# A graph-network layer with residual and layer norm: VectorE takes four weight copies, W1l goes ahead of the last piece of x

**Profiler page.** How to read it: one execution, slowest core, us unless ns; L and a number is a source line. 1 busy time by engine, 2 the same in 40 slices (tenths; PEclk the granted TensorE clock), 3 DMA queues, 4 the chain that set the end, 5 groups by cost and what they waited for, 6 DMA issues and landing times.

```text
span 529.4 us, 6738 instructions
## 1 busy us (share of the span) xinstructions
PE 503.7 (95%) x2619; PEld 286.0 (54%) x2619; DVE 256.6 (48%) x567; ACT 166.7 (31%) x312; POOL 47.1 (9%) x40
## 2 busy tenths in 40 slices
PE   3888789999999999999999999999999999999995
PEld 3554455445544544554445444545966666666665
DVE  4775666647754865576465344301142264233232
ACT  2357743432243334334423332211233032111111
POOL 5601103001200400030001000100000000000000
PEclk9989999999999999999999999999999999999999
DMA  6581181018231200210030003000549623211111
GB/s 161 109 196 27 34 341 69 0 31 297 58 152 45 71 0 21 75 31 1 23 94 1 0 19 81 19 10 25 142 128 334 238 75 90 59 50 43 55 39 40
DMA packets 23711, 43.45 MB, mean 82 GB/s; under 512 B 3280, under 2 KB 20810, under 8 KB 22907
## 3 DMA queue, kind: packets, MB, share of 16 engines
q1 hardware_dynamic: 21713, 41.53, 26.5%
q0 software_dynamic: 896, 0.90, 0.8%
q10 hardware_dynamic: 1066, 0.53, 0.3%
HBM read 24.85 MB, written 18.10 MB: 81 GB/s over the span
## 4 chain that ended last, share of the span: by engine, by line
PE 86%; DMA 6%; DVE 3%; ACT 3%; issue 1%; SPq 1%; POOL 0%; ACTq 0%; DVEq 0%
PE bank L1199 85%; DMA counts<-in_L_gnn_W1l 3%; DMA work<-z_rows 1%; ACT parts L1077 1%; DMA counts<-in_dst,counts 1%; ACT counts L1084 1%; DVE work L779 1%; DMA counts<-in_dst 1%; SPq L464 1%; DVE counts L801 1%; DVE parts L786 1%; DMA work<-in_src,chunk_index 0%; ACT counts L1062 0%; PE bank L1363 0%; ACT counts L1070 0%
## 5 line engine op out<-in xcount | busy, mean ns | idle before, releaser
L1199 PE MATMUL bank<-counts 128*128 128x500 f32 (+3 forms) x450 | 188.7, 551 | 4.1 <-ACT counts L1070 2.9
L1199 PE MATMUL bank<-counts,parts 125*128 125x500 f16 (+1 forms) x700 | 144.9, 351 | 1.3 <-ACT counts L1084 1.3
L779 DVE TENSOR_TENSOR work<-work 128x1024 f16<-128x1024 f16 (+4 forms) x164 | 108.5, 708 | 68.9 <-PE bank L1199 68.9
L1199 PE MATMUL bank<-parts,counts 125*125 125x512 f16 (+1 forms) x650 | 135.6, 371 | 0.9 <-DVE parts L786 0.9
L1084 ACT CAST counts<-bank 128x500 f16<-128x500 f32 (+1 forms) x157 | 89.5, 576 | 126.6 <-PE bank L1199 126.5
L1199 PEld LDWEIGHTS bank<-parts,counts 125*125 125x125 f16 x650 | 87.3, 136 | 49.2 <-DVE parts L786 1.8
L1199 PEld LDWEIGHTS bank<-counts 128*128 128x128 f32 (+1 forms) x450 | 75.7, 188 | 58.0 <-issue 48.6
L1199 PEld LDWEIGHTS bank<-counts,parts 125*128 125x128 f16 x700 | 61.5, 97 | 56.2 <-issue 2.9
L1199 PEld LDWEIGHTS bank<-work 128*128 128x128 f16 x625 | 48.3, 100 | 57.6 <-issue 39.1
L1199 PE MATMUL bank<-work 128*128 128x125 f16 x625 | 61.4, 222 | 3.5 <-ACT counts L1084 2.1
L1011 DVE SCALAR_TENSOR_TENSOR work<-bank,udegree,work 125x256 f32<-125x256 f32 x25 | 12.1, 483 | 77.0 <-PE bank L1199 55.0
(11 more groups left out here) (110 smaller groups left out, 210.9 us busy)
## 6 DMA issues: line engine op xcount, KB each, us to landing
counts_strips<-counts SPq DMA_DIRECT2D x2, 3125.0 KB, 12.8
counts<-counts_strips SPq DMA_DIRECT2D x1, 6250.0 KB, 22.1
z_rows<-counts SPq DMA_DIRECT2D x25, 120.0 KB
work<-z_rows SPq DMA_DIRECT2D x5, 600.0 KB
work<-residual_rows SPq DMA_DIRECT2D x25, 120.0 KB
out_dram<-work SPq DMA_DIRECT2D x25, 120.0 KB
xs<-in_x SPq DMA_DIRECT2D x6, 480.0 KB
residual_rows<-xs SPq DMA_DIRECT2D x5, 480.0 KB
```

What stands on the lines that cost most here:

```text
L779: return V.tensor_tensor(hot[:, at % 2, 0:pairs, :, 0:r], each, mine, ALU.is_equal)
L1199: return M.matmul(o, a, b, start=start, stop=stop)
```

**Old kernel.**

| | us |
|---|---|
| kernel, median of 3 runs | 531.66 |
| the profiled execution | 531.27 |
| its span in the trace | 529.4 |
| TensorE busy | 503.7 (95%) |
| VectorE busy | 256.6 (48%) |
| ScalarE busy | 166.7 (31%) |
| GpSimd busy | 47.1 (9%) |

**Reference program.**

```python
def sage_conv(x, edge_index, Wl, bl, Wr):
    src, dst = (edge_index[0], edge_index[1])
    agg = jax.ops.segment_sum(x[src], dst, num_segments=3125)
    cnt = jax.ops.segment_sum(jnp.ones((53125,), x.dtype), dst, num_segments=3125)
    agg = agg / jnp.maximum(cnt, 1.0)[:, None]
    return agg @ Wl.T + bl + x @ Wr.T

# x: (3125, 256) f32; src, dst: (53125,) int32, sorted by dst
# W1l, W1r: (512, 256); W2l, W2r: (256, 512)
h = relu(sage_conv(x, edge_index, W1l, b1l, W1r))
y = x + sage_conv(h, edge_index, W2l, b2l, W2r)
out = (y - mean(y)) / sqrt(var(y) + 1e-5)      # per row of 256
```

**Change tried.** Three things change. W1l is loaded ahead of the last piece of x, not behind it. The pieces M, P, S, D, O, L and J of the list move two places later, except for R 1. The last four turned tiles (T 4 to T 7, W2l and W2r) are copied from PSUM by VectorE in place of ScalarE, with a semaphore of their own; VectorE does so in its first phase, behind batch 12 of the one-hot operands and ahead of the low part of x's fourth group of five tiles.

```diff
@@ -259,6 +259,7 @@
         w_back = sem("w_back")
         early_turned = sem("early_turned")
         early_copied = sem("early_copied")
+        late_copied = sem("late_copied")
         early_summed = sem("early_summed")
         early_stored = sem("early_stored")
         early_out = [sem(f"early_out{i}") for i in range(2)]
@@ -370,8 +371,8 @@
                 if s == 1:
                     rest += [("T", 2), ("T", 3)]
             rest += [("T", k) for k in range(4, WBANKS)]
-            after = {8: [("M", 0)], 10: [("P", 0)], 11: [("S", 0)], 12: [("D", 0)], 13: [("O", 0), ("S", 1)],
-                     15: [("L", 0), ("S", 2)], 17: [("J", 0), ("S", 3)], 19: [("S", 4)], len(rest) - 1: [("R", 1)]}
+            after = {10: [("M", 0)], 12: [("P", 0)], 13: [("S", 0)], 14: [("D", 0)], 15: [("O", 0), ("S", 1)],
+                     17: [("L", 0), ("S", 2)], 19: [("J", 0), ("S", 3)], 21: [("S", 4)], len(rest) - 1: [("R", 1)]}
             for i, piece in enumerate(rest):
                 plan.append(piece)
                 plan += after.get(i, [])
@@ -384,6 +385,9 @@
         BRANCH = FIRST.index(("J", 0))
         BEFORE, AFTER = FIRST[:BRANCH], FIRST[BRANCH + 1:]
         TURNS = [(what, n) for what, n in FIRST if what in "TX"]
+
+        LATE_T = range(4, WBANKS)
+        AHEAD = len(TURNS) - len(LATE_T)
 
         def turn_at(what, n):
 
@@ -478,14 +482,16 @@
             for i, (a, b) in enumerate(XPIECES):
                 if i == XFIRST:
                     sp.wait_ge(gathered, 32)
+                if i == len(XPIECES) - 1:
+                    sp.dma_start(w1_in[:, 0], w1l.rearrange("(m p) f -> p m f", p=P)).then_inc(w_in[1], 16)
                 sprayed(x_in[:, a:b, :], node_rows(x, a * T, b - a), x_in_at[i])
-            sp.dma_start(w1_in[:, 0], w1l.rearrange("(m p) f -> p m f", p=P)).then_inc(w_in[1], 16)
             sp.dma_start(w2_in[:, 0], w2l.rearrange("(o p) h -> p o h", p=P)).then_inc(w_in[2], 16)
             sp.dma_start(w2_in[:, 1], w2r.rearrange("(o p) h -> p o h", p=P)).then_inc(w_in[3], 16)
             sp.dma_start(b2_row, b2l.partition_broadcast(P)).then_inc(b2_in, 16)
 
             def store_weights():
-                sp.wait_ge(early_copied, turn_at("T", WBANKS - 1) + 1)
+                sp.wait_ge(early_copied, AHEAD)
+                sp.wait_ge(late_copied, len(LATE_T))
                 sp.dma_start(wT_dram, weights_first).then_inc(w_stored, 16)
 
             def spill(s):
@@ -921,11 +927,21 @@
             dve.wait_ge(odd_summed, 1)
             V.tensor_copy(flag, bank[DEG][0:1, AT_ODD:AT_ODD + 1]).then_inc(flag_ready, 1)
 
+            def copy_weights(k):
+
+                _, w2T = split_weights(weights_first)
+                at, to = turn_at("T", k), W_ORDER[k]
+                dve.wait_ge(early_turned, at + 1)
+                V.tensor_copy(w2T[:, to - 2 * FT, :], bank[EARLY[at % 2]]).then_inc(late_copied, 1)
+
             def finish_first():
                 join_rows(1)
                 for c in range(NSPLIT):
                     if 9 + c < batches_in(0):
                         hot_batch(0, 9 + c)
+                    if c == 3:
+                        for k in LATE_T:
+                            copy_weights(k)
                     if c == 4:
                         take_slots(1)
                     dve.wait_ge(high_ready, c + 1)
@@ -1134,7 +1150,7 @@
                     if what == "L":
                         act.wait_ge(flag_ready, 1)
                         slow.append(act.value_load(flag[0:1, 0:1]))
-                    elif what == "T":
+                    elif what == "T" and n not in LATE_T:
                         copy_weights(n)
                     elif what == "X":
                         copy_early_x(*n)
@@ -1213,7 +1229,9 @@
                 at, to = turn_at("T", k), W_ORDER[k]
                 for i in {0: (0,), 2: (1,), 4: (2, 3)}.get(k, ()):
                     pe.wait_ge(w_in[i], 16)
-                if at >= 2:
+                if at - 2 >= AHEAD:
+                    pe.wait_ge(late_copied, at - 1 - AHEAD)
+                elif at >= 2:
                     pe.wait_ge(early_copied, at - 1)
                 for i in range(4):
                     if to < 2 * FT:
@@ -1330,7 +1348,8 @@
                             if build:
                                 pe.wait_ge(window_stored, NWIN if s == NFULL else (s + 1) * WPS)
                             if s == 0:
-                                pe.wait_ge(early_copied, len(TURNS))
+                                pe.wait_ge(early_copied, AHEAD)
+                                pe.wait_ge(late_copied, len(LATE_T))
                         if s == 0:
                             if n % XC == 0:
                                 pe.wait_ge(low_ready, n // XC + 1)
```

**Predicted.** TensorE was taken as bound by its waits for the first 69 us, then by fixed work. The terms put the aggregation 0.4 us later, or about 1 us earlier if the clock holds: 531.7 us, range 530.3 to 533.0 us.

**Outcome.** The edit cost 1.0% of the run time.

The change made the kernel slower: 537.36 us median (535.65 to 538.55, 5 runs) against 532.35 us of before (531.5 to 533.97, 5 runs), ratio 1.0103, interval [1.0078, 1.0128]. By the medians that is 5.0 us, by the ratio 5.5 us (0.0103 of 532 us).

A forecast was written before the change was run, and what follows sets the result against it.

The forecast's parts named there:

- The mechanism it named: TensorE, early without the wait for W1l, waits some 4 us for VectorE's one-hot batch, and its clock then falls.
- Its sum: The first aggregation on TensorE starts at about 69.4 us, 0.4 us later than at 69.03 us.
- case of a clock that holds: If the clock holds through TensorE's new wait, the first aggregation starts about 1 us earlier.
- when the piece lands: The last piece of x lands behind W1l, near 35.5 us in place of 34.49 us.
- how long half clock lasts: Behind TensorE's new wait, under the large f32 products, the fallen clock costs about 1.5 us.
- from that window to the end of the products of x: TensorE's window moves to about 41.0 us; the last product of x and W1r ends near 62.1 us, 0.5 us ahead.
- the branch, and the tail behind it: Ahead of the aggregation: branch, 1.44 us of issue before, and two high parts of 1.3 us, set against ScalarE's saved copies.
- the copies: Four copies of up to 0.60 us leave ScalarE before the aggregation, about 1.9 us net of overlap.
- the half clock behind the wait for W1l: On TensorE over 35.6 to 39.0 us, 0.54 granted; it goes with the wait, about 1.5 us more gained.

**Why the prediction was wrong.**

It forecast 531.7 us with no clear difference (530.3 to 533.0 us); measured were 537.36 against 532.35 us, 1.03% slower by the ratio. The mechanism it named was there. Its sum failed: the delay of the piece, the half clock and the work up to the aggregation were put too small, and two gains too large. (Its sum, an aggregation 0.4 us later, gives 532.1 us; the 531.7 us lies between that and its case of a clock that holds.)

**The main cause, stated outright.** Loading W1l first delays the last piece of x. VectorE takes the maximum of that piece ahead of the one-hot batch that TensorE's next window needs, so TensorE stands still for VectorE, and then runs f32 products at half clock. With the order of loads and list alone changed and all copies left on ScalarE, the kernel took 538.67 us; TensorE waited 4.54 us at 42.23 us, and the granted clock was 0.50 from 41.0 to 47.7 us. With the full change and that one batch moved ahead of the maximum, it took 532.66 us (ratio to before 1.0011, [0.9975, 1.0046]), 4.7 us less than the change as it was. So nearly the whole loss hangs on this wait and the half clock behind it. Less what the removed wait for W1l (2.02 us) gave back, they cost 2.5 us: with W1l loaded first but the list in its old order, the kernel took 534.27 us.

**Step that failed first: when the piece lands.** The prediction put it near 35.5 us, 1 us later than 34.49 us, which is where W1l had landed before (35.6 us). It landed at 36.79 us with the new order alone and at 37.14 us with the new loads and the old list, 2.3 to 2.65 us later. In that stretch the loads moved some 200 GB/s (197 GB/s over 18 to 38 us as a mean, with 171 to 225 in most slices up to 33 us), and W1l's 512 KB take 2.6 us at that rate. The 1.1 us between the last two landings of before was not W1l's transfer time: it would have taken 477 GB/s, and all loads together moved 356 GB/s over 34 to 36 us. So part of W1l had moved before the piece landed. The Trainium skill, "DMA: Bandwidth & Descriptors", section "Queues, rings and completion order", says that each DMA engine consumes the descriptors of a ring in order; that a full W1l of delay was passed on to the piece behind it agrees. The window came at 42.23 us, not at about 41.0 us: 1.2 us.

**Second: how long half clock lasts.** The prediction took about 1.5 us for it, from the stretch of 3.4 us at 0.54 before. Behind a wait of 4.5 us it lasted from 40.88 to 47.70 us, twice as long. From the window to the start of the third product of x behind it it took 6.94 us (42.23 to 49.17), against 5.27 us before (39.92 to 45.19), which itself holds a wait of 0.45 us; so about 2.1 us, 0.6 us more than forecast. The Trainium skill, "TensorE: Matmul & The Clock Gate", section "HAM oscillation — how this bites in real kernels", warns that an idle gap before a burst makes the burst run cold; the waits of 4.54 and 4.75 us here agree.

**Third: from that window to the end of the products of x.** The forecast leaves 21.1 us for it (41.0 to 62.1 us), 1.5 us of them for the clock, so 19.6 us at full clock. With the loads put back and the later list kept (scale, flag and branch two pieces later) it took 20.7 us at full clock (39.47 to 60.2 us). One part is a wait of 1.01 us for the one-hot batch behind the flag sum, which the prediction named without a price.

**Fourth: the branch, and the tail behind it.** The prediction charged the branch, which now stands close to the end of the phase, with the 1.44 us of issue that it had cost TensorE, set ScalarE's saved copies against it, and so left 7.3 us from the last product of x to the aggregation (62.1 to 69.4 us). It took 8.7 us with the loads put back and the later list kept (60.2 to 68.9 us), and as long in the changed kernel. What it left out is that ScalarE takes the branch too. ScalarE showed 2.18 us of issue there with the loads put back and 2.25 us in the changed kernel, then wrote a high part for 1.36 us, and only then stored the window that TensorE waited for; before, its 1.90 us lay beside long products. TensorE lost the clock as well: with the loads put back it showed 2.33 us of issue at 63.97 us and then half clock from 64.4 to 67.8 us. All five profiles with the later list have half clock in this tail, none of the four with the old list has. With the new order alone it went on to 78.42 us, and the first 16 products of the aggregation took 5.36 in place of 3.55 us. By medians the later list cost 2 us with the loads put back (533.65 us); the profiles show 1.1 us of it up to the aggregation. How much is ScalarE's branch and how much the clock, no run separates.

By these figures, 1.2, 0.6, 1.1 and 1.4 us come on top of the 0.4 us that the prediction had: an estimate of 4.7 us, where the medians differ by 5.0 us.

**Over-rated: the copies.** The prediction took 1.9 us off ScalarE as a gain. With only the copies moved, the kernel took 531.62 us, the same as before. The first aggregation started 1.16 us earlier, 0.37 us of it from an earlier landing of x, and TensorE then waited 0.92 us for VectorE's next batch. In the new order the copies did help: with all of them on ScalarE the kernel took 538.67 us, with four on VectorE 537.36 us.

**Over-rated: the half clock behind the wait for W1l.** The prediction counted its end as a gain of 1.5 us. With only the copies moved, TensorE waited 2.25 us for W1l and ran on at full clock, so this gain is not there to be had in every execution.

**What wasn't the cause.** In the profile of the changed kernel, full clock came at 24.04 us in place of 11.95 us, and the product at 25.58 us slipped to 29.97 us. It looks like the whole loss. But the kernel with the new order alone had full clock at 16.98 us and was slower still, because a TensorE that arrives sooner only waits longer for the same piece. The profiled run of the changed kernel started late, waited only 1.62 us and was its fastest, 535.65 us. The other four, 536.62 to 538.55 us, have a mean granted clock of 0.986 to 0.989 against its 0.996, so more half clock after the start. That they started sooner and paid with the wait is likely, but none of them has a profile. Whether the change makes a late start more likely is open too.

The half of the prediction that held: the wait for W1l went, the gain turned into a wait at the very window that was named, of the size named (some 4 us forecast, 4.54 us measured with the new order alone), and the clock fell under it. In the profile of the changed kernel itself, with its late start, that wait was 1.62 us and the clock held.

**What to carry to other kernels.**

When two loads are swapped, price the one that moves back by the bytes now ahead of it at the rate of that stretch, not by the distance of two landings, and follow it through the in-order engine that reads it: what stands behind that reader and doesn't need the data is held as well. Moving such work ahead of the read cost one line here and was worth nearly the whole loss. A wait of TensorE is priced with the half clock that may follow it. A branch is priced on every engine that takes it, and here it cost less with long products behind it.

**What the runs showed of the hardware that was not expected.**

- The granted clock of the stretches view reads 1.00 up to the first recorded change, whatever the clock is. Of the changed kernel:

```profile
14.00:16.00 2.00, 2.00 (x3) 0.60 (x3) 1.97 (x4) 0.00 (x0) 1.16 (x2) 1.00 0.00 0
```

Three products fill these 2 us, and the four from 12.72 us took 3.70 us, twice the 1.94 us at full clock. The durations tell the level (1.2 GHz of 2.4), the column does not.
- Full clock was first recorded between 10.97 us (only the copies moved) and 24.73 us (the full change with the batch moved), though TensorE's list is the same up to there in all kernels but the two with 48 small products added at the start. The Trainium skill, "TensorE: Matmul & The Clock Gate", section "What's actually happening", calls the number of slow products at the start variable from run to run; these profiles agree, and the product of x that follows started between 25.22 and 30.29 us. With the 48 small products, from 1.54 us on, full clock came at 4.4 and 5.08 us and was lost again, at 7.82 us for 17 us and at 11.9 us for 3.4 us, so they bought no time.
- A wait of some 2 us was followed by half clock in one execution and not in others: 2.02 us for W1l in the kernel before was, 2.25 us with only the copies moved and 2.47 us in the kernel before with the 48 products were not.
- The issue time of the branch is no fixed price on TensorE. With the old list it was 1.44 and 1.55 us at the branch in two profiles, and none is listed there in the two others. With the later list 0.23 to 0.37 us stood at the branch in all five, and in four of them 1.64 to 2.33 us followed in the middle of the second short turn behind it. ScalarE showed 1.90 to 2.30 us in all nine.
